# A two-pass graph filter with layer norm: first pass seven banks wide, no first-pass block transposed on TensorE

**Profile.** How to read it: one execution, slowest core, us unless ns; L and a number is a source line. 1 busy time by engine, 2 the same in 40 slices (tenths; PEclk the granted TensorE clock), 3 DMA queues, 4 the chain that set the end, 5 groups by cost and what they waited for, 6 DMA issues and landing times.

```text
span 366.5 us, 4452 instructions
## 1 busy us (share of the span) xinstructions
PE 359.0 (98%) x1596; PEld 295.4 (81%) x1596; DVE 328.9 (90%) x312; ACT 276.1 (75%) x241; POOL 63.4 (17%) x134
## 2 busy tenths in 40 slices
PE   8899999999999999999999999999999999999995
PEld 6688788888888888888888888888888888888884
DVE  3899889899888997999989988999898998999994
ACT  4887778788687877897887776886967868688741
POOL 0000000000000005918000170703408062000000
PEclk9999999999999999999999999999999999999999
DMA  7999999999999999999999999999999999999910
GB/s 247 415 410 411 422 421 411 420 423 419 419 424 418 424 419 415 382 383 397 390 418 408 417 394 402 387 397 419 385 416 397 406 412 385 424 425 419 406 45 29
DMA packets 27445, 141.60 MB, mean 386 GB/s; under 512 B 4896, under 2 KB 7584, under 8 KB 12576
## 3 DMA queue, kind: packets, MB, share of 16 engines
q1 hardware_dynamic: 23184, 139.16, 94.1%
q0 software_dynamic: 4096, 2.11, 2.2%
q10 hardware_dynamic: 144, 0.07, 0.1%
HBM read 137.12 MB, written 2.10 MB: 380 GB/s over the span
## 4 chain that ended last, share of the span: by engine, by line
PE 87%; DMA 7%; SPq 2%; DVE 2%; ACT 1%; issue 1%; ACTq 0%
PE ps_acc L755 29%; PE ps_acc L766 29%; PE ps_acc L758 28%; DMA raw<-in_a_wide 7%; SPq L283 2%; PE ps_turn L709 1%; DVE a_lo L457 1%; PE ps_acc L716 1%; ACT a_hi L312 1%; SPq L251 0%; DVE stat L563 0%; DVE x_lo L449 0%; DVE mean_var L610 0%; DVE sums L558 0%; ACT rows L379 0%
## 5 line engine op out<-in xcount | busy, mean ns | idle before, releaser
L457 DVE TENSOR_TENSOR a_lo<-raw,a_hi 128x2048 fp32r<-128x2048 f32 (+2 forms) x162 | 291.9, 1838 | 27.6 <-ACT a_hi L312 26.0
L312 ACT ACTIVATE a_hi<-raw 128x2048 fp32r<-128x2048 f32 (+2 forms) x162 | 248.1, 1556 | 57.2 <-DMA raw<-in_a_wide 29.9
L755 PE MATMUL ps_acc<-a_hi,x_hi 128*128 128x512 f32 x256 | 101.3, 396 | 2.1 <-ACT a_hi L312 2.0
L758 PE MATMUL ps_acc<-a_hi,x_lo 128*128 128x512 f32 x256 | 100.2, 391 | 0.0
L755 PE MATMUL ps_acc<-a_hi,y_hi 128*128 128x512 f32 x252 | 98.3, 390 | 0.0
L758 PE MATMUL ps_acc<-a_hi,y_lo 128*128 128x512 f32 x252 | 98.1, 389 | 0.0
L766 PE MATMUL ps_acc<-a_lo,x_hi 128*128 128x512 f32 x256 | 69.0, 390 | 0.0
L766 PE MATMUL ps_acc<-a_lo,y_hi 128*128 128x512 f32 x252 | 67.5, 390 | 0.0
L755 PEld LDWEIGHTS ps_acc<-a_hi,x_hi 128*128 128x128 f32 x256 | 48.3, 189 | 14.3 <-issue 2.8
L766 PEld LDWEIGHTS ps_acc<-a_lo,x_hi 128*128 128x128 f32 x256 | 48.0, 188 | 10.5 <-DVE a_lo L457 0.6
L758 PEld LDWEIGHTS ps_acc<-a_hi,x_lo 128*128 128x128 f32 x256 | 48.4, 189 | 9.7
(11 more groups left out here) (51 smaller groups left out, 74.1 us busy)
## 6 DMA issues: line engine op xcount, KB each, us to landing
raw<-in_a_rows SPq DMA_DIRECT2D x64, 1024.0 KB, 9.4
raw<-in_a_wide SPq DMA_DIRECT2D x36, 1024.0 KB, 12.1
raw<-in_a_cols SPq DMA_DIRECT2D x16, 1024.0 KB, 10.6
raw<-in_a_wide SPq DMA_DIRECT2D x22, 512.0 KB, 12.5
out<-rows SPq DMA_DIRECT2D x7, 256.0 KB, 9.9
landed<-sums POOLq DMA_DIRECT2D x80, 16.0 KB, 6.0
raw<-in_a_wide SPq DMA_DIRECT2D x4, 256.0 KB, 3.6
x_raw<-in_x SPq DMA_DIRECT2D x2, 512.0 KB, 12.8
```

Source lines behind the costliest of these rows:

```text
L312: nc.scalar.activation(a_hi[:, u % SPLIT, span(u, h)], raw[:, u % RAW, span(u, h)], ACT.Copy)\
L457: nc.vector.tensor_tensor(a_lo[:, u % SPLIT, span(u, h)], raw[:, u % RAW, span(u, h)], a_hi[:, u % SPLIT, span(u, h)].bitcast(F32), ALU.su ...
L755: nc.tensor.matmul(acc, side_hi[:, tile], part, start=k == 0, stop=False)
L758: mm = nc.tensor.matmul(acc, side_lo[:, tile], part, start=False, stop=False)
```

**Starting point.**

| | before |
|---|---|
| median of the runs (lowest to highest) | 369.45 us (369.42 to 369.72) |
| the profiled execution | 368.54 us, span 366.5 us |
| TensorE matmul busy | 359.0 us (98%), granted clock 0.998 |
| VectorE busy | 328.9 us (90%) |
| ScalarE busy | 276.1 us (75%) |
| GpSimd busy | 63.4 us (17%) |
| DMA | 141.60 MB, mean 386 GB/s |
| VectorE transpose of a 128 x 512 block | 0.71 us each, x8 |
| `y_lo` of a moved spectrum | 344 ns for each of four instructions that overlap |
| GpSimd's issue of one small transfer | 0.50 us, 6.0 us to landing |

**Task.**

```python
# x: (4096, 128), adj: (4096, 4096), evals: (4096,), t: (1,), all float32
t_eff = jnp.clip(t[0], 1e-08, None)
x_spec = jnp.einsum('nk,nc->kc', adj, x)                 # first pass
coefs = jnp.exp(-evals * t_eff)[:, None]
out = jnp.einsum('nk,kc->nc', adj, coefs * x_spec)       # second pass
x = _layernorm(x + out, axis=-1)                         # over the 128 channels
```

**Patch.** The first pass is seven blocks wide over 56 units, and its eighth block follows over 8 units and accumulates in the bank that the transposes used. All eight spectra are turned by VectorE and the small transfers, with four landing places for two before. The second pass begins with three output blocks side by side over 24 units, so that a spectrum is needed only every three units; the other five blocks follow one after the other. Output block 5 joins the moved ones; blocks 6 and 7 still use TensorE's transposes.

```diff
-WIDE = 6
+WIDE = 7
-MOVED = 5
-EARLY = range(3, 6)
+MOVED = 6
+ABREAST = 3
+SPREAD = 3
+TRIP = 6
+BANKS = 5
...
-        ps_acc = pb("ps_acc", [P, WIDE + 1, W])
+        ps_acc = pb("ps_acc", [P, WIDE, W])
...
         def bank(b):
 
-            return b if b < WIDE else 0 if b % 2 else WIDE
+            if b == BLOCKS - 1:
+                return ps_turn[:].rearrange("p m c -> p (m c)")
+            return ps_acc[:, b if b < BLOCKS else (b - BLOCKS) % BANKS]
...
-            return HEAD - 1 if b < WIDE else (b + 1) * PER_BLOCK - 1
-
-        def turned_after(b):
-
-            if b == WIDE:
-                return PHASE - WIDE - 1
-            return HEAD + 2 * b if b < WIDE else (b + 1) * PER_BLOCK
...
+            if b < WIDE:
+                return HEAD - 1
+            return PHASE + ABREAST * PER_BLOCK - 1 if BLOCKS <= b < BLOCKS + ABREAST else (b + 1) * PER_BLOCK - 1
+
+        def turned_after(g):
+
+            return PHASE + ABREAST * PER_BLOCK + SPREAD * g + g // ABREAST if g <= ABREAST else (BLOCKS + g + 1) * PER_BLOCK
...
+        def early_squares(b):
+
+            return sums[:, b % 2] if b % T < 2 else rows[:, b % 2].rearrange("p m c -> p (m c)")
+
+        def early_landed(b):
+
+            return landed[:, b % 2] if b % T < 2 else x_raw[:, (MOVED + b % 2) * W:(MOVED + b % 2 + 1) * W]
...
         def squares_due(u):
 
-            return [b for b in EARLY if HEAD + 2 + 2 * (b - EARLY.start) == u]
+            return [b for b in range(BLOCKS) if HEAD + 2 + (b if b < T else SPREAD * b) == u]
 
         def early_due(u):
 
-            return [b for b in EARLY if HEAD + 10 + 4 * (b - EARLY.start) == u]
+            return [b for b in range(BLOCKS) if HEAD + 2 + TRIP + SPREAD * b == u]
...
-            def take_sums(b):
-
-                act.wait_ge(lo_used, last_unit(b) + 1)
-                if turns(b) > 2:
-                    act.wait_ge(turned, turns(b) - 2)
-                nc.scalar.activation(sums_of(b), ps_acc[:, bank(b)], ACT.Copy).then_inc(sums_ready, 1)
...
             def turn_spectra(b):
 
-                dve.wait_ge(lo_used, HEAD)
-                dve.wait_ge(x_lo_ready, len(X_ENDS) - 1)
-                nc.vector.transpose(early_squares(b), ps_acc[:, b]).then_inc(spectra_ready, 1)
+                dve.wait_ge(lo_used, last_unit(b) + 1)
+                if b >= T:
+                    dve.wait_ge(spectra_landed[b % T], 16 * T * T)
+                nc.vector.transpose(early_squares(b), bank(b)).then_inc(spectra_ready, 1)
...
                     return ps_acc[:, b], k, x_hi, x_lo
-                acc, k = ps_acc[:, bank(u // PER_BLOCK)], u % PER_BLOCK * T + i
+                if PHASE <= u < PHASE + ABREAST * PER_BLOCK:
+                    k, g = divmod((u - PHASE) * T + i, ABREAST)
+                    return bank(BLOCKS + g), k, y_hi, y_lo
+                acc, k = bank(u // PER_BLOCK), u % PER_BLOCK * T + i
                 return (acc, k, x_hi, x_lo) if u < PHASE else (acc, k, y_hi, y_lo)
...
-                if b == BLOCKS and q in EARLY:
-                    pe.wait_ge(moved_lo_ready, q - EARLY.start + 1)
-                elif b == BLOCKS:
-                    pe.wait_ge(y_lo_ready, turns(q))
+                if u >= PHASE and b < BLOCKS + ABREAST and (u - PHASE) % ABREAST == 0:
+                    pe.wait_ge(moved_lo_ready, (u - PHASE) // ABREAST + 1)
...
-            for u in range(UNITS - 1):
-                unit(u)
-                for b in due(u, 0):
-                    turn(b)
+            for u in range(UNITS - 1):
+                unit(u)
+                for g in due(u, 0):
+                    turn(g)
```

More of the change, by code:

```diff
@@ L94, in build @@
         lo_used = sem("lo_used")
-        sums_ready = sem("sums_ready")
         turned = sem("turned")
-        y_hi_ready = sem("y_hi_ready")
-        y_lo_ready = sem("y_lo_ready")
         eps_ready = sem("eps_ready")
@@ L102, in build @@
         spectra_ready = sem("spectra_ready")
-        spectra_landed = [sem(f"spectra_landed{i}") for i in range(2)]
+        spectra_landed = [sem(f"spectra_landed{i}") for i in range(T)]
         moved_hi_ready = sem("moved_hi_ready")
@@ L180, in bank @@
         def bank(b):
-            return b if b < WIDE else 0 if b % 2 else WIDE
+            if b == BLOCKS - 1:
+                return ps_turn[:].rearrange("p m c -> p (m c)")
+            return ps_acc[:, b if b < BLOCKS else (b - BLOCKS) % BANKS]
         def late_bank(m):
-            return ps_acc[:, 1 if m == T // 2 else 3, :C]
+            return ps_acc[:, 3 if m == T // 2 else 6, :C]
         def second_bank():
-            return ps_acc[:, 2, :HALF]
+            return ps_acc[:, BANKS, :HALF]
         def late_tiles(h):
@@ L196, in last_unit @@
         def last_unit(b):
-            return HEAD - 1 if b < WIDE else (b + 1) * PER_BLOCK - 1
-        def turned_after(b):
-            if b == WIDE:
-                return PHASE - WIDE - 1
-            return HEAD + 2 * b if b < WIDE else (b + 1) * PER_BLOCK
[L206 to L212, removed]
-        def early_squares(b):
-            return x_raw[:, (MOVED + b - EARLY.start) * W:(MOVED + b - EARLY.start + 1) * W]
@@ L218, in early_landed @@
-        def early_landed(b, m):
-            return landed[:, b % 2].rearrange("p (q m c) -> p m q c", m=T, c=Q)[:, m]
+            if b < WIDE:
[3 more added lines that the diff above has]
+            return PHASE + ABREAST * PER_BLOCK + SPREAD * g + g // ABREAST if g <= ABREAST else (BLOCKS + g + 1) * PER_BLOCK
+        def early_squares(b):
+            return sums[:, b % 2] if b % T < 2 else rows[:, b % 2].rearrange("p m c -> p (m c)")
@@ L222, in squares_due, with early_tile @@
+        def early_landed(b):
+            return landed[:, b % 2] if b % T < 2 else x_raw[:, (MOVED + b % 2) * W:(MOVED + b % 2 + 1) * W]
+        def early_tile(b, m):
+            return early_landed(b).rearrange("p (q m c) -> p m q c", m=T, c=Q)[:, m]
         def squares_due(u):
-            return [b for b in EARLY if HEAD + 2 + 2 * (b - EARLY.start) == u]
+            return [b for b in range(BLOCKS) if HEAD + 2 + (b if b < T else SPREAD * b) == u]
         def early_due(u):
-            return [b for b in EARLY if HEAD + 10 + 4 * (b - EARLY.start) == u]
+            return [b for b in range(BLOCKS) if HEAD + 2 + TRIP + SPREAD * b == u]
@@ L230, in due, with moved_due @@
+        def moved_due(u, lag):
+            return [g for g in range(MOVED) if turned_after(g) + lag == u]
         def due(u, lag):
[L232 to L240, removed]
+            return [g for g in range(MOVED, BLOCKS - 1) if turned_after(g) + lag == u]
@@ L242, in stores_at @@
         def stores_at(u):
-            return moved_due(u, BACK + SPLIT + RAW - 1) + [b - BLOCKS for b in due(u, SPLIT + RAW + 2) if b >= BLOCKS + MOVED]
+            return moved_due(u, BACK + SPLIT + RAW - 1)
         block = ctx.enter_context(nc.Block())
@@ L253, in load_x_turned @@
             def load_x_turned():
-                sp.wait_ge(moved_lo_ready, len(EARLY))
+                sp.wait_ge(moved_lo_ready, BLOCKS)
                 sp.dma_start(x_raw[:, MOVED * W:], x_turned[:, MOVED * W:]).then_inc(x_turned_loaded, 16)
@@ L285, in _ @@
                     load_x(n)
-                if u == PHASE + 3 * PER_BLOCK:
+                if u == PHASE + 5 * PER_BLOCK:
                     load_x_turned()
@@ L291, in _ @@
                         .then_inc(t_loaded, 16)
+            store(BLOCKS - 3)
             store(BLOCKS - 2)
@@ L313, in round_unit @@
                         .then_inc(hi_ready, 1)
-            def take_sums(b):
-                act.wait_ge(lo_used, last_unit(b) + 1)
-                if turns(b) > 2:
-                    act.wait_ge(turned, turns(b) - 2)
-                nc.scalar.activation(sums_of(b), ps_acc[:, bank(b)], ACT.Copy).then_inc(sums_ready, 1)
[L322 to L330, removed]
             def round_moved_y(b):
-                act.wait_ge(spectra_landed[b % 2], 16 * T * T * ((b - EARLY.start) // 2 + 1))
+                act.wait_ge(spectra_landed[b % T], 16 * T * T * (b // T + 1))
+                if b == 0:
+                    act.wait_ge(coef_ready, 1)
                 for m in range(T):
@@ L337, in round_moved_y @@
                     y = nc.scalar.activation(y_hi[:, k * C:(k + 1) * C].rearrange("p (q c) -> p q c", c=Q),
-                                             early_landed(b, m), ACT.Copy, scale=coef[:, k:k + 1])
+                                             early_tile(b, m), ACT.Copy, scale=coef[:, k:k + 1])
                 y.then_inc(moved_hi_ready, 1)
@@ L384, in _ @@
             for u in range(UNITS):
[L385 to L393, removed]
+                for g in due(u, SPLIT + 1):
+                    take_std(g)
                 for g in moved_due(u, BACK + 2):
@@ L429, in move_spectra @@
             def move_spectra(b):
-                pool.wait_ge(spectra_ready, b - EARLY.start + 1)
-                if b >= EARLY.start + 2:
```

(89 more changed lines are left out.)

**Estimate beforehand.** TensorE was taken to bound the kernel: 369.45 - 2.9 (transposes) + 0.3 (stall) gives 366.8 us, and a thinner stream of x at the start may give back 0.2, so 366.6 us, range 365.8 to 368.9.

**Outcome.** New time over old: 1.0372, so slower.

The changed kernel took 383.84 us (median; 382.24 to 384.72) against 369.48 us before (369.42 to 369.72): a ratio of 1.0372, 95% interval 1.0347 to 1.0397. The forecast was 366.6 us. The profiled execution after took 383.95 us, with a span of 382.1 us.

The account below looks back on a forecast made before the run.

Parts of the forecast that it names:

- it just keeps pace: Spectra's trip: 16 GpSimd issues of 0.5 us, 6 us to landing, repeating every three units (8.2 us), just keeps up.
- eight units for its trip: Each spectrum's trip through GpSimd's small transfers to landing was given eight units to arrive.
- a wait of the third output block for a store: Between units 98 and 108, the third add waits for one store; part of the slower case of 370.5 us.
- The stall from VectorE's debt: Four output blocks within eleven units: near 10 us of VectorE work against 5 us of slack, 0.3 us of stall.
- VectorE's lead can carry a debt of near 5 us: At four output blocks within eleven units, VectorE's lead absorbs the debt, as 5.4 us of extra work was before.
- a pile-up that moves from unit 114 to 122: Late in the output blocks, the earlier kernel's pile-up at unit 114 comes back at unit 122; no separate size given.
- The term that held: TensorE's queue loses six of seven transpose groups, 0.48 us each: 2.9 us gained.
- VectorE stays level while the spectra arrive: Over 28 units, eight spectra transposed and scaled cost VectorE some 14.5 us against 14 us of slack, so no loss.
- The strongest way to the other side: VectorE's debt at units 98 to 108 and GpSimd-paced spectra (8 us) stall TensorE 4 us: 370.5 us; slower chance 0.09.

**Why the prediction was wrong.**

**The main cause of the loss: full transfers of spectra drain too slowly.** The changed kernel needs a new spectrum (the turned 512-column result of a first-pass block) every three units, 8.16 us. GpSimd can issue its 16 small transfers in 7.8 us, and the forecast took that pace and one landing time of 6 us and called it enough. In the changed kernel the last three spectra reached ScalarE 10.4 and 9.0 us apart. With spectra 4 to 7 transposed sooner, so that GpSimd issued without a pause, they still came 10.0 and 10.4 us apart and landings took up to 18.1 us. ScalarE waits for them in its own order ahead of the next units' rounding, so TensorE loses both split parts: the 24 units in which spectra arrive took 74.19 us where 65.28 us is the time without a stall. With the transfers of the spectra left out they took 65.28 us and the kernel 371.97 us, 11.9 us less than the changed one. With the early transposes, the same number of issues and packets and an eighth of the bytes they took 65.28 us too (374.28 us in all), where full transfers took 72.36 us (381.45 us in all). So the limit is the drain and neither GpSimd's pace nor VectorE.

**The step that failed is "it just keeps pace".** It compared issue with need and left the transfer engines out of the sum, though they were fully loaded while the kernel before moved a spectrum. From 160 to 176 us (columns: stretch, its length, busy time of PE, PEld, DVE, ACT and POOL, granted clock, busy share of the transfer engines, GB/s) that share was 1.02, where 1 is all sixteen busy throughout:

```profile
160.00:176.00 16.00, 16.00 (x74) 13.27 (x73) 15.33 (x15) 13.84 (x19) 7.83 (x16) 1.00 1.02 394
```

That share alone doesn't tell, as it was 1.00 with the small transfers (186 to 251 us), without a stall. The step also gave every spectrum eight units for its trip; the order of the changed kernel gives spectra 0 and 4 to 7 six. Six more units for spectra 4 to 7 took 1.8 us off the 8.9 us of stalls, so the shorter time is the smaller part.

The Trainium skill, DMA: Bandwidth & Descriptors, section "Issuing engines are not separate DMA queues", says that transfers started by ScalarE, SyncE or GpSimd all run on the same 16 engines and interleave. The runs fit that, though none takes the matrix stream away: the small transfers' median from issue to landing was 8.4 us with full spectra and 5.2 us with an eighth of their bytes, beside the same stream.

**3.1 us of the loss is a second wait for a landing.** In the changed kernel VectorE transposes output block 2 six units after output block 0, in the same buffer, and so has to wait until block 0 has landed. It waited 3.80 us there, 2.59 us with the small transfers and 0.66 us with none. The 38 units from 88 to 126 took 113.50, 112.26 and 110.36 us in the three, and the differences (1.24 and 1.90 us) are those of the waits (1.21 and 1.93 us). The 1.90 us is a late start of GpSimd: it began to move block 0 2.5 us after the transpose with full and with small spectra, and 0.6 us after it with none. The 1.24 us goes with VectorE, which at block 0's transpose was 1.0 us further behind TensorE with full transfers than with small ones. With the blocks five units apart, and nothing else, the stretch fell to 110.30 us. The forecast named a wait of the third output block for a store, and not this one.

**The stall from VectorE's debt was put at 0.3 us and is 5 to 6.** The direction was seen: the adding and normalizing of outputs now begins at unit 98 where it began at unit 82, with 0.5 us of slack per unit. The step that failed is that VectorE's lead can carry a debt of near 5 us. Without the spectra's transfers, 3.7 us were lost from unit 98 to 108 (309.26 - 278.37 = 30.89 us against 27.20), just where the forecast had summed that debt, and 6.5 us up to unit 126 (110.36 us for the stretch, with 103.84 us as the time without a stall). What came later it called a pile-up that moves from unit 114 to 122, but six moved blocks and block 6 all fall within 29 units, and what one group leaves behind the next one finds. And a block costs more than its instructions: VectorE also sits idle 0.7 to 1.3 us while ScalarE normalizes before it rounds, a wait that the forecast left out. With the blocks five units apart, five splits and a block took 14.60 us against 13.60 us of TensorE. Spacing the blocks evenly left 110.05 us, one unit more between their steps (with their rows kept in place) left 108.87 us, and halving VectorE's splits there left 104.54 us. By the times of whole kernels, 371.97 - 366.87 = 5.1 us is VectorE's lack of room, and 1.35 us could be had back by moving steps and keeping the rows in place.

**The term that held is the gain.** The forecast took 2.9 us off for six groups of four transposes. With the transfers left out and VectorE's splits halved, the kernel takes 366.87 us, 2.8 us under the kernel before, timed beside it (369.63). That is a net figure, with 0.7 us of stall left in it. The forecast that VectorE stays level while the spectra arrive held as well: that stretch had no stall once the landings were out of it.

**The strongest way to the other side had one cause right and one half right, and too small a size.** It named VectorE's debt, and a spectrum chain, but one paced by GpSimd's issues, and put all together at 4 us. By the trace it is 8.9 + 3.1 + 6.5 = 18.5 us of stalls, against 2.9 us of gain: 15.6 us, which is the difference of the two profiled spans (by the medians it is 14.4 us).

**What to carry to other kernels.**

When a step is moved from a busy engine to small transfers, compare the time between needs with the time between landings, measured with full-sized transfers beside the kernel's own stream, and not with the pace of issuing or with one transfer's median. An engine with 0.5 us of slack per unit pays a fixed sum of work only over a fixed number of units: a schedule that makes results ready later takes those units away, and here even spacing didn't give them back. A wait in an engine that works in order costs the lead of everything behind it, so count the trip against the lead that is left and not against the full one.

**What the runs showed that was not expected.**

- Landings fall behind while the issuing engine goes on at its pace: with full transfers issued every 0.50 us the time to landing went from 5.2 us at the least to 18.1 us at the most.
- The first of GpSimd's transfers of outputs after those of spectra started late. In the changed kernel the transpose ended at 260.71 us and the first issue began at 263.24 us, 2.5 us later; in the kernel before it was 0.6 us for the first block and 0.3 us for a later one (252.66 to 252.96), although spectra had been moved there too. Without the spectra's transfers the first issue came 0.6 us after the transpose. No run isolates what GpSimd does in that time.
- Leaving out the spectra's transfers and spreading the outputs gained 11.9 and 2.9 us alone and 11.9 us together: the spreading had only removed the 3.1 us wait that the first edit removes as well.
